# Expert layers with their layernorm moved in by chunks, weights loaded in advance, the router beside the shared experts, and one unit of eight going down in plain fp32

## The edit

The layernorm of the two expert layers is done inside the expert phase, in four chunks of four tiles, with GpSimd raising the variance to the power -0.5 instead of a square root on ScalarE; the transposes, rounding and low parts follow chunk by chunk, and the router's products stand between the first units. The weights of experts 0 and 1 are loaded at the start of the program (for the second expert layer, at the end of the first). The gates are transposed at unit 16 instead of 12. The last of the eight units of each expert goes down as one fp32 matmul, from unsplit weights (an extra GpSimd copy, `w_whole`) and an unsplit hidden, so that it has no rounding on ScalarE and no subtraction on VectorE. Most semaphores are cleared and given out anew before the fourth layer.

```diff
 # load_phase, at the end of the loads
+            for e in range(2):
+                sp.dma_start(s.raw[:, e, :], d["experts"][e, :, :]).then_inc(s.raw_loaded[e], 16)
 # expert_ffn_phase
-    TURN_AT = 12
+    TURN_AT = 16
+    WHOLE = UNITS - 1
+    ROUTE_AT = 4
...
-            load_w(0, 0)
-            load_w(1, 1)
             next_w(2, 0)
...
             next_w(E - 1, 0)
             next_g(E - 1, 0)
+            if before == 0:
+                sp.wait_ge(gelu_done, ALL)
+                sp.wait_ge(w_step, 2 * E)
+                load_w(0, 0)
+                load_w(1, 1)
...
         def _(pool):
-            pool.memset(zeros[:, :], 0.0).then_inc(zeroed, 1)
-            pool.wait_ge(zeroed, 1)
-            pool.memset(gates[:, 0:S, :], 1.0).then_inc(zeroed, 1)
-            pool.memset(beats[:, :, :, :], 0.0).then_inc(zeroed, 1)
-            pool.memset(gatesT[:, :], 0.0).then_inc(zeroed, 1)
-
             def split(e, at, parity):
 
                 w = raw[:, parity, 2:ROW]
...
                 if not known(e) or e >= 2:
                     pool.wait_ge(down_done, at - UNITS)
+                pool.tensor_tensor(w_whole[:, parity, :], w[:, 2 * F - P:2 * F], zeros[:, 0:P], ALU.add)
                 pool.tensor_tensor(w_hi[:, parity, :], w, zeros[:, :], ALU.add).then_inc(w_step, 1)
                 pool.wait_ge(w_step, e * 2 + 1)
                 pool.tensor_tensor(w_lo[:, parity, :], w, w_hi[:, parity, :].bitcast(F32), ALU.subtract).then_inc(w_step, 1)
 
-            all_experts(pool, split)
+            def invert(c):
+
+                at = slice(TPC * c, TPC * c + TPC)
+                pool.wait_ge(moments_done, TPC * (c + 1))
+                pool.tensor_scalar(var_eps[:, at], moments[:, at, 1], LN_EPS, None, ALU.add).then_inc(var_done, 1)
+                pool.wait_ge(var_done, c + 1)
+                pool.tensor_tensor(rstd[:, at], var_eps[:, at], power[:, :], ALU.pow).then_inc(rstd_done, 1)
...
+            invert(0)
+            split(0, 0, 0)
+            for c in range(1, NC):
+                invert(c)
+            pool.memset(gates[:, 0:S, :], 1.0).then_inc(zeroed, 1)
+            for e in range(R):
+                pool.memset(beats[:, :, e, e], 0.0).then_inc(zeroed, 1)
+            all_experts(pool, expert)
...
             def go_down(e, at, u, parity):
                 k, cols = u // 2, slice(W2 + P * (u % 2), W2 + P * (u % 2) + P)
-                pe.wait_ge(lo_done, at + (u + 1))
+                if u == WHOLE:
+                    if shared(e):
+                        pe.wait_ge(whole_done, e + 1)
+                    else:
+                        pe.wait_ge(gated_done, at + (UNITS - S * UNITS))
+                    pe.matmul(acc[:, k, :], w_whole[:, parity, :], h_whole[:, parity, :], start=False,
+                              stop=True, skip_group_check=True).then_inc(down_done, 1)
+                    return
+                pe.wait_ge(lo_done, e * (UNITS - 1) + (u + 1))
...
+                    if known(at) and at + u < UNITS and u % 2 == 0:
+                        if u == 0:
+                            turn_input(0)
+                        else:
+                            turn_input(u // 2)
+                            route(u // 2 - 1)
                     go_up(e, at, u, parity)
+                    if known(at) and at + u == UNITS - 1:
+                        route(NC - 1)
...
             def round_hidden(e, at, u):
+                if u == WHOLE:
+                    return
...
+                    if known(at) and at + u == UNITS + 1:
+                        act.wait_ge(gate_step, 3)
+                        act.activation(prob[:, :, :], score[:, :, :], ACT.Exp).then_inc(exp_done, 1)
...
+            def low_hidden(e, at, u, parity):
+                if u == WHOLE and shared(e):
+                    dve.wait_ge(gelu_done, at + (u + 1))
+                    dve.tensor_copy(h_whole[:, parity, :], h[:, u % RING, :]).then_inc(whole_done, 1)
+                if u == WHOLE:
+                    return
...
+                        step = at + u - LO_LAG
+                        if step == 2:
+                            best_score()
+                        if step == ROUTE_AT:
                             softmax()
-                        if 3 <= at + u < 3 + NC:
-                            add_normed(at + u - 3)
-                        if at + u < 10:
-                            compare(COMPARISONS[3 * (at + u):3 * (at + u) + 3])
-                        if at + u == 10:
+                        if ROUTE_AT < step <= ROUTE_AT + 7:
+                            compare(COMPARISONS[4 * (step - ROUTE_AT - 1):4 * (step - ROUTE_AT)])
+                        if step == ROUTE_AT + 7:
                             choose()
...
+                        if ROUTE_AT + 7 < step <= ROUTE_AT + 7 + NC:
+                            add_normed(step - ROUTE_AT - 8)
...
+            x_stats(0)
+            combine(0)
+            x_stats(1)
+            combine(1)
+            norm(0)
+            x_stats(2)
+            combine(2)
+            low_input(0)
+            norm(1)
+            x_stats(3)
+            combine(3)
+            low_input(1)
+            norm(2)
+            low_input(2)
+            norm(3)
+            low_input(3)
 # program
-NORMED_APART = (1, 3, 4, 5)
+NORMED_APART = (1, 4)
...
+        used_up = nc.snapshot_sems()
         for n, step in enumerate(steps[:STAGES]):
+            if n == 3:
+                nc.clear_and_free_semaphores(nc.allocated_since(used_up))
+                nc.all_engine_barrier()
```

More of the change, by code:

```diff
@@ L93, in load_phase @@
     with ExitStack() as ctx:
-        loaded = s.semaphores.enter_context(nc.semaphore("loaded"))
+        loaded = nc.alloc_semaphore(name="loaded")
         block = ctx.enter_context(nc.Block())
@@ L137, in sem @@
         def sem(name):
-            return s.semaphores.enter_context(nc.semaphore(f"tern_{name}"))
+            return nc.alloc_semaphore(name=f"tern_{name}")
         def sb(name, shape):
@@ L217, in sem @@
         def sem(name):
-            return s.semaphores.enter_context(nc.semaphore(f"{tag}_{name}"))
+            return nc.alloc_semaphore(name=f"{tag}_{name}")
         def sb(name, shape, dt=F32):
@@ L1309, in _, with expert_ffn_phase @@
             pairs(dve, steps)
[L1312 removed]
+def expert_ffn_phase(nc, s, d, tag, before):
     E, R, F, TOP = 17, 15, 256, 3
@@ L1333, in ps @@
             return ctx.enter_context(nc.psum_tensor(f"{tag}_{name}", shape, F32))
-        raw = sb("raw", [P, 2, ROW])
+        raw, w_loaded = s.raw, s.raw_loaded
+        w_loaded0 = (16 * 9 * before, 16 * 8 * before)
+        stats, moments = sb("stats", [P, NT, 6]), sb("moments", [P, NT, 2])
+        var_eps, rstd, power = sb("var_eps", [P, NT]), sb("rstd", [P, NT]), sb("power", [P, TPC])
+        w_whole = sb("w_whole", [P, 2, P])
         w_hi, w_lo = sb("w_hi", [P, 2, 2 * F], F32R), sb("w_lo", [P, 2, 2 * F], F32R)
@@ L1356, in expert_ffn_phase @@
                                                            sem("down_done"))
-        gated_done = sem("gated_done")
-        ADDED = 6 + NC
+        gated_done, whole_done = sem("gated_done"), sem("whole_done")
+        ADDED = 6
         block = ctx.enter_context(nc.Block())
-        logits = up[:, RING - 1, 0:NT * R].rearrange("p (t e) -> p t e", e=R)
+        logits = acc[:, NC - 1, 0:NT * R].rearrange("p (t e) -> p t e", e=R)
         ALL = E * UNITS
@@ L1374, in all_experts, with x_turn, tiles @@
                 expert(e, e * UNITS, e % 2)
+        def x_turn(c):
+            return acc[:, min(c, NC - 2), :]
+        def tiles(c):
+            return range(TPC * c, TPC * c + TPC)
         def shared(e):
@@ L1444, in split, with expert, turn_input, route @@
                 pool.tensor_tensor(w_lo[:, parity, :], w, w_hi[:, parity, :].bitcast(F32), ALU.subtract).then_inc(w_step, 1)
-            all_experts(pool, split)
+            def invert(c):
[4 more added lines that the diff above has]
+                pool.tensor_tensor(rstd[:, at], var_eps[:, at], power[:, :], ALU.pow).then_inc(rstd_done, 1)
+            def expert(e, at, parity):
+                if not (known(e) and e == 0):
+                    split(e, at, parity)
+            pool.memset(power[:, :], -0.5).then_inc(zeroed, 1)
+            pool.memset(zeros[:, :], 0.0).then_inc(zeroed, 1)
+            pool.wait_ge(zeroed, 2)
+            invert(0)
[6 more added lines that the diff above has]
+            all_experts(pool, expert)
         @block.tensor
         def _(pe):
-            for t in range(NT):
-                mm = pe.matmul(logits[:, t, :], token_tile(s.xT, t), s.gate_w[:, :], start=True, stop=True)
-            mm.then_inc(logits_done, 1)
+            def turn_input(c):
+                if c == NC - 1:
+                    pe.wait_ge(n_split, c)
+                    pe.wait_ge(xT_done, c)
+                for t in tiles(c):
+                    pe.wait_ge(normed_done, t + 1)
```

(70 more changed lines are left out.)

57 lines of the change are left out of this document (27 added, 30 removed).

## What the kernel has to compute

```python
x = x + 0.5 * _L0_ffn_ref(_layernorm(x), ...)      # ternary ffn
x = x + _L0_attn_ref(_layernorm(x), ...)           # decay attention
x = x + 0.5 * _L0_ffn_ref(_layernorm(x), ...)      # ternary ffn
x = x + 0.5 * _L1_ffn_ref(_layernorm(x), ...)      # experts
x = x + _L1_attn_ref(_layernorm(x), ...)           # softmax attention
x = x + 0.5 * _L1_ffn_ref(_layernorm(x), ...)      # experts

def _layernorm(x, axis=-1, eps=1e-05):
    m = jnp.mean(x, axis=axis, keepdims=True)
    v = jnp.var(x, axis=axis, keepdims=True)
    return (x - m) / jnp.sqrt(v + eps)

def _L1_ffn_ref(x, sW1, sb1, sW2, sb2, rW1, rb1, rW2, rb2, gW, gb):
    # one shared expert of 512 hidden, 15 routed ones of 256, three chosen per token
    def _expert_stack(x, W1, b1, W2, b2):
        h = jax.nn.gelu(jnp.einsum('btd,edf->ebtf', x, W1) + b1[:, None, None, :], approximate=False)
        return jnp.einsum('ebtf,efd->ebtd', h, W2) + b2[:, None, None, :]
    shared_enc = _expert_stack(x, sW1, sb1, sW2, sb2).sum(0)
    weights = jax.nn.softmax(x @ gW + gb, axis=-1)
    topv, topi = jax.lax.top_k(weights, TOP_K)
    gated = (jax.nn.one_hot(topi, E_ROUTER, dtype=weights.dtype) * topv[..., None]).sum(axis=-2)
    router_out = _expert_stack(x, rW1, rb1, rW2, rb2)
    return shared_enc + jnp.einsum('ebtd,bte->btd', router_out, gated) + x
```

## Where the time went without the edit

| What | Value |
|---|---|
| median of three runs | 1497.38 us |
| the profiled execution, its span | 1500.32 us, 1498.5 us |
| TensorE matmul busy (share of the span) | 1278.7 us (85%) |
| VectorE, ScalarE, GpSimd busy | 1052.2, 813.7, 393.0 us |
| first expert layer: first statistic of its layernorm | 326.88 us |
| its first up product, its first gating | 345.34 us, 383.10 us |
| second expert layer: first statistic of its layernorm | 1249.19 us |
| 430 to 480 us (experts in steady state): TensorE, VectorE busy | 46.08 of 50 us, 49.47 of 50 us |
| granted TensorE clock in that stretch | 1.00 |

### One profiled run, no edit

The page is one execution under the profiler, slowest core; times in us unless marked ns, Lnnn a source line. Parts: engine busy times, 40 slices in busy tenths (PEclk is TensorE's granted clock), DMA queues, the critical chain, the costliest instruction groups (busy, mean ns, idle before and its releaser), DMA issues. The chain is left out here.

```text
span 1498.5 us, 28528 instructions
## 1 busy us (share of the span) xinstructions
PE 1278.7 (85%) x9570; PEld 939.1 (63%) x9570; DVE 1052.2 (70%) x2094; ACT 813.7 (54%) x1675; POOL 393.0 (26%) x332
## 2 busy tenths in 40 slices
PE   3774589677899995899999999999999986889997
PEld 3632455465677773566666676666667665567776
DVE  4646668567799995466666666666666655799997
ACT  2434244346688882455545555455554554678886
POOL 1234434123222222322222222222222202032220
PEclk9988689798999996899999999999999997999999
DMA  4000000000333320000000000000000000123332
GB/s 138 1 0 0 0 2 2 1 1 23 108 105 114 122 73 8 6 2 5 5 4 4 0 7 0 7 0 7 0 7 0 3 2 14 75 84 126 106 105 64
DMA packets 18488, 49.89 MB, mean 33 GB/s; under 512 B 2514, under 2 KB 9042, under 8 KB 14418
## 3 DMA queue, kind: packets, MB, share of 16 engines
q1 hardware_dynamic: 18420, 49.01, 9.7%
HBM read 47.67 MB, written 1.33 MB: 33 GB/s over the span
## 5 line engine op out<-in xcount | busy, mean ns | idle before, releaser
L1206 ACT ACTIVATE layer_prob<-layer_score,layer_neg_max 128x1024 f32<-128x1024 f32 (+7 forms) x256 | 189.0, 741 | 277.4 <-DVE layer_neg_max L1266 161.2
L1546 ACT ACTIVATE layer_h<-layer_up,layer_raw 128x512 f32<-128x512 f32 x272 | 187.5, 689 | 95.2 <-PE layer_up L1472 80.0
L1183 DVE COPY layer_probT<-layer_turned 128x384 f32<-128x384 f32 (+1 forms) x192 | 93.3, 486 | 161.0 <-PE layer_turned L1115 159.9
L1575 DVE TENSOR_TENSOR layer_gated<-layer_h,layer_gate 128x512 f32<-128x512 f32 x240 | 191.6, 798 | 20.5 <-DMA layer_gate<-layer_gate_rows 10.2
L1052 POOL TENSOR_TENSOR layer_by_sin<-layer_by_sin,rope 128x512 f32<-128x512 f32 x64 | 81.3, 1271 | 462.9 <-DVE layer_by_sin L1250 462.9
L1115 PE MATMUL layer_turned<-ident,layer_prob 128*128 128x128 f32 x1152 | 177.7, 282 | 19.3 <-ACT layer_probT L1188 18.4
L1580 DVE TENSOR_TENSOR layer_h_lo<-layer_gated,layer_h_hi 128x512 fp32r<-128x512 f32 x240 | 190.9, 797 | 0.0
L1115 PEld LDWEIGHTS layer_turned<-ident,layer_prob 128*128 128x128 f32 x1152 | 126.3, 141 | 81.1 <-issue 34.5
L1133 PE MATMUL layer_out<-layer_probT,layer_v 128*64 128x128 f32 x2304 | 155.0, 279 | 12.1 <-ACT layer_probT L1188 7.7
L1096 PE MATMUL layer_score<-layer_k,layer_q 64*128 64x512 f32 (+3 forms) x768 | 161.5, 526 | 2.0 <-ACT layer_prob L1206 2.0
L1533 ACT ACTIVATE layer_h_hi<-layer_gated 128x512 fp32r<-128x512 f32 x240 | 149.0, 622 | 0.0
(11 more groups left out here) (218 smaller groups left out, 2285.9 us busy)
## 6 DMA issues: line engine op xcount, KB each, us to landing
layer_gate<-layer_gate_rows SPq DMA_DIRECT2D x30, 1024.0 KB, 4.6
layer_raw<-in_experts SPq DMA_DIRECT2D x34, 257.0 KB, 2.7
rope<-in_rope SPq DMA_DIRECT2D x1, 2048.0 KB, 8.5
layer_w_in<-in_attn_in SPq DMA_DIRECT2D x8, 128.0 KB, 2.0
out<-x SPq DMA_DIRECT2D x1, 1024.0 KB, 5.1
layer_w_in<-in_attn_in SPq DMA_DIRECT2D x8, 64.0 KB, 1.8
layer_w_out<-in_attn_out SPq DMA_DIRECT2D x8, 64.0 KB, 1.8
maa_w<-in_maa_w SPq DMA_DIRECT2D x1, 320.0 KB, 8.0
```

The lines of the kernel that those rows point to most:

```text
L1206: act.activation(prob[:, n % NPROB, head, 0:P * (i + 1)], score[:, at:at + P * (i + 1)], ACT.Exp, bias=neg_max[:, n, head:head + 1], accum ...
L1546: act.activation(h[:, u % RING, :], up[:, u % RING, :], ACT.Gelu, bias=raw[:, parity, u % 2:u % 2 + 1])\
L1575: dve.tensor_tensor(gated[:, u % RING, :], h[:, u % RING, :], gate[:, parity, 512 * (u // 2):512 * (u // 2) + 512], ALU.mult).then_inc(gat ...
```

## Forecast, written ahead of the run

A loop through GpSimd and TensorE, not VectorE, was taken to set each expert's pace. 1497 + 20 (boundaries) - 10 (start) + 2 (semaphores) = 1509 us; predicted 1508 us, range 1485 to 1523.

## On the chip

The edit cost 3.1% of the run time.

The changed kernel takes 1545.69 us (median of four runs, 1541.46 to 1547.85) beside 1497.57 us for the kernel before: a ratio of 1.031, with a 95% interval of 1.027 to 1.035. The profiled execution took 1543.87 us, its span 1542.1 us.

The account below looks back on a forecast made before the run.

Parts of the forecast that it names:

- the start wins something: Start of each expert layer, first statistic to first gating: expected 5 us won per layer, 10 us in all.
- the waits for the square root and some for the router: VectorE between first statistic and gates: these waits fall away, the same operations remain; part of the 5 us per layer.
- the lateness of the logits: Router in the start of each expert layer: the logits come only after the eighth unit; no size of its own.
- The loop at each expert's boundary: Steady state: GpSimd's split and TensorE set an expert's pace, not VectorE; 0.7 us lost at each of 28 boundaries.
- The GpSimd copy: Copy of the unsplit weights ahead of the split, on the loop at each expert's boundary: put at 0.5 us.
- the fp32 product: Plain fp32 down product on the loop: about 0.90 us against 0.68 for three fp32r ones, so 0.2 us lost.
- The sum of 20 us: Loss over about 14 boundaries in each of two expert layers: 28 x 0.7 = 20 us.
- The 2 us forecast for the clearing of semaphores: Clearing the semaphores: gives 2 us back, added to the forecast time.

## Afterwards

### Why the prediction was wrong

**The main cause.** The change made the kernel slower mainly because the two expert layers start later, and less because each expert takes longer. In the traces the two layers grew by 40.5 us. Of this 25.9 us (12.5 and 13.4) arise between the first statistic of the layernorm and the first gating of a routed expert, and 14.6 us after it. The runs agree: with the fp32 unit taken out of the changed kernel it still took 1539.9 us beside 1502.1 for the kernel before, while the fp32 unit alone in the kernel before took 1517.5. The gates came 53.2 and 53.8 us after the first statistic, 40.8 and 40.5 in the kernel before. In the two layers 3.8 and 5.8 us of this stand before the last low part of the input, and 10.9 and 9.7 us between it and the router's softmax; from there to the gates some 2 us were won. With two queue orders of the start mended (each chunk transposed one chunk earlier, the router as soon as its data are there), and nothing else, the gates came at 39.1 and 41.6 us.

**The step that failed: "the start wins something".** The forecast summed VectorE's work in the start, found it nearly the same, and let the waits for the square root and some for the router fall away: 5 us won per layer. In the kernel before VectorE waited 0.28 us there for the square root and 3.3 for the router. What counted was the order of the queues. Each chunk of 512 tokens goes from VectorE (normalize) to TensorE (transpose), ScalarE (round) and VectorE (low part), and in TensorE's queue the transposes of a chunk stand behind router products of an earlier chunk and both up products of the chunk before, which in turn need that chunk's low part. So the four chunks do not overlap: their low parts came 5 to 7 us apart, and VectorE waited 10.8 us for them, where the kernel before waited 2.1. With each chunk transposed one chunk earlier the last low part came 6.0 and 6.5 us earlier and the gates 7.9 and 4.3 us; the kernel took 1528.6 us beside 1502.1 for the kernel before.

**The router beside the experts cost as much again.** The last router products stand behind the eighth up product, the scores behind three low parts of the hidden, the exponential behind the ninth gelu: 10.8 us from the last low part of the input to the softmax, where in the kernel before the exponential was done while the low parts ran. With these three placed as soon as their data were there, that distance was 4.4 us and the gates came 7.1 and 6.1 us earlier. The forecast named the lateness of the logits in half a sentence and gave it no price.

**Moving the transposes of the gates from unit 12 to 16** was not priced either. In the changed kernel it costs next to nothing, since the gates are late anyway: TensorE begins on them 0.05 us after they are ready. With both queue orders mended it began 4.3 us after they were ready, and from gates to first gating it took 18.7 and 18.2 us instead of 15.5 and 15.1. No run moved the transposes back alone.

**The loop at each expert's boundary was right, and its sum came out by luck.** Forecast: the pace is set by a loop through GpSimd's split and TensorE, not by VectorE, which looks full; 0.7 us lost per boundary, 20 us in all. Measured: 12.83 us for an expert instead of 12.01, so 0.82 us. The two terms were mis-sized against each other. The GpSimd copy was put at 0.5 us and the fp32 product at 0.2; with the copy behind the split an expert took 12.02 to 12.12 us, so the copy's place was 0.7 to 0.8 us and the rest of the unit 0.1 or less. That kernel took 1520.4 us beside 1502.1. The sum of 20 us was met by two errors that cancel: twelve full boundaries per layer at 0.82 us are 19.7 us, where the forecast had fourteen at 0.7. The net loss after the first gating was smaller, 14.6 us, because one boundary per layer became about 3 us shorter: in the kernel before, GpSimd's rounding of the fourth expert's weights took 4.02 us beside VectorE's backlog, in the changed kernel 1.75 us (first line before, second after):

```profile
388.72 4.02 POOL L1442 TENSOR_TENSOR layer_w_hi<-layer_raw,layer_zeros 128x512 fp32r<-128x512 f32 x1 [12.04 <-PE layer_acc L1480]
...
405.03 1.75 POOL L1462 TENSOR_TENSOR layer_w_hi<-raw,layer_zeros 128x512 fp32r<-128x512 f32 x1
```

With the fp32 unit taken out of the changed kernel alone, the same operation took 6.41 us. So the fp32 unit is no loss once its copy is off the loop: with the copy behind the split in the changed kernel, the two layers took 6.8 us less from the first gating on than in the kernel before, and that one move won at least as much as both queue orders together: 20.7 us in the traces, against 18.3.

The Trainium skill, "SBUF — State Buffer", section "Who interferes with whom", says that a VectorE operation with two inputs in SBUF and a GpSimd operation that reads SBUF contend, that the port pair they share is an exclusive lock, and that the order of issue decides who blocks. The trace agrees at the boundary: the copy of 128 columns took 0.41 us at the start of the layer and 0.78 to 0.83 beside VectorE's multiplications, which took 0.68 us alone and up to 1.75 beside GpSimd. Read as a wait for the one operation that issued first, the rule does not fit the backlog, and there the measurement decides: 6.41 us are many VectorE operations, one every 0.60 us, and not the end of one.

**The end of it.** The fp32 unit alone, in the kernel before, cost 15.4 us (1517.5 beside 1502.1): as forecast in direction, and by the loop that the forecast named. The 2 us forecast for the clearing of semaphores hardly matter: VectorE's wait at the layer's start grew from 0.32 to 1.25 us, and the 2.2 us by which everything before that came later is seen as well in a kernel whose program up to there was unchanged (first statistic at 328.99 us, against 326.88).

**What stays open.** TensorE's granted clock was 0.57 from 330 to 350 us in the changed kernel and 0.59 in the kernel before. The first up products of the changed kernel begin 0.43 us apart at a granted clock of 0.50 (1.2 GHz), against 0.23 us in steady state (granted 1.00, 2.4 GHz). From 355 to 360 us the two kernels differ: 0.54 in the changed one, whose TensorE had idled 2.27 us until 350.9 us, and 1.00 in the kernel before. With the chunks transposed one chunk earlier it was 1.00 too. So the clock moved with the order of the queues, and how much of each chunk's round is the clock was not separated from the order; with the order changed, the gates moved by 4 to 8 us. Nor was GpSimd's split of the first two experts' weights separated, which now runs beside the normalization: four normalizations took VectorE 2.7 to 2.9 us beside it and 1.1 without. The mended order of the chunks brought the gates 7.9 us forward in the first layer and 4.3 in the second; the low parts gained alike, so the difference arises behind them, and its cause is not known. No run had the copy behind the split and both queue orders together.

### What to carry to other kernels

A prologue cut into chunks overlaps only if each engine's queue has the next chunk's work ahead of the work that waits for this chunk; write down for every in-order queue what stands in front of the first instruction of the next chunk, and sum the round through all engines, not the work of one. When work is taken off an engine that looks full, look first for the loop that sets the pace, here a buffer's release, a split and the product behind it, and put no operation into it that could run after it. A step of a side chain (a router, a table) that moves behind main work takes over the pace of that work, so give its lateness a price even if none of its operations grew.

### What the runs showed of the hardware that was not expected

GpSimd can be kept out for many operations of VectorE, not only one: an addition of 128 x 512 elements that takes 1.09 us undisturbed took 1.5 to 1.8 us in steady state, and 4.02 and 6.41 us where VectorE worked off a backlog without gaps. A stretch without gaps does not decide it alone: in the changed kernel the addition at 405.03 us took 1.75 us, though VectorE had had no gap since 403.46. What decides it stays open.

A plain fp32 product of 128 x 512 took about 0.87 us of TensorE's queue (two records; 454.28 to the next but one product at 455.38, less 0.23 for the one between), against 0.68 for three fp32r ones. The Trainium skill, "FP8 and Floating Point Precision", section "TensorE Precision Notes", gives true fp32 four passes through the array. An estimate by it is four times the 0.23 us of an fp32r product, 0.92 us, so the trace agrees.
